# Four layer-end stages of a graph network: copy order, filler matmuls and two moved sums

**Profile.** The page is one execution under the profiler, slowest core; times in us unless marked ns, Lnnn a source line. Parts: engine busy times, 40 slices in busy tenths (PEclk is TensorE's granted clock), DMA queues, the critical chain, the costliest instruction groups (busy, mean ns, idle before and its releaser), DMA issues. The chain is left out here.

```text
span 11357.6 us, 448599 instructions
## 1 busy us (share of the span) xinstructions
PE 8424.3 (74%) x151642; PEld 7144.0 (63%) x151643; DVE 8642.5 (76%) x21889; ACT 6261.6 (55%) x14808; POOL 5061.4 (45%) x5203
## 2 busy tenths in 40 slices
PE   6444444288989988996776787778877788777877
PEld 6444444288877768886656667557675576655865
DVE  6776676578889999997675785966868758678367
ACT  0222222179977768996205436965359763588410
POOL 1777777734420001111461570743716527356057
PEclk8555555589999999998998888989999998899999
DMA  6655553269989979996976997969989689897997
GB/s 219 188 180 180 177 166 89 63 244 330 332 272 259 258 215 304 322 323 215 323 266 260 280 269 295 317 212 292 275 290 316 208 304 278 275 320 252 363 330 259
DMA packets 1297725, 2929.43 MB, mean 258 GB/s; under 512 B 381368, under 2 KB 925682, under 8 KB 1272400
## 3 DMA queue, kind: packets, MB, share of 16 engines
q1 hardware_dynamic: 956540, 1976.18, 50.5%
q0 software_dynamic: 296704, 823.09, 24.5%
q10 hardware_dynamic: 44116, 125.96, 3.9%
HBM read 1753.54 MB, written 1104.99 MB: 252 GB/s over the span
## 5 line engine op out<-in xcount | busy, mean ns | idle before, releaser
L574 POOL DMA_INDIRECT rows_s<-place_rec,place_index x1568 | 1523.0, 971 | 530.9 <-issue 515.0
L665 PE MATMUL place_slot_ps<-place_runs,place_oh_turned 50*128 50x100 f32 x3136 | 728.4, 424 | 1073.1 <-ACT place_oh_turned L613 1030.9
L2955 POOL DMA_INDIRECT hop_x<-cols_all,hop_index x864 | 986.8, 1142 | 1020.5 <-ACT hop_index L2962 751.9
L665 PEld LDWEIGHTS place_slot_ps<-place_runs,place_oh_turned 50*128 50x128 f32 x3136 | 683.0, 327 | 1103.7 <-issue 1091.7
L2971 ACT ACTIVATE hop_parts<-hop_x,mask 128x64 f32<-128x64 f32 x5184 | 1258.5, 334 | 3.5 <-DMA hop_x<-cols_all,hop_index 3.3
L3018 PEld LDWEIGHTS hop_sums_ps<-hop_parts,hop_onehot 128*128 128x128 bf16 x18144 | 586.7, 97 | 644.1 <-issue 643.7
L1853 POOL DMA_DIRECT2D cm_onehot<-hot_d x288 | 152.7, 530 | 1776.1 <-POOLq L107 977.3
L3018 PE MATMUL hop_sums_ps<-hop_parts,hop_onehot 128*128 128x64 bf16 x18144 | 687.5, 192 | 326.5 <-DVE hop_parts L3000 319.8
L2760 POOL DMA_INDIRECT mask_cols<-cols_all,mask_index x432 | 432.3, 1001 | 796.0 <-ACT mask_index L2784 683.8
L2757 POOL DMA_INDIRECT mask_cols<-cols_all,mask_index x432 | 672.2, 1556 | 255.9 <-ACT mask_index L2784 168.1
L622 ACT COPY place_rec<-keys 128x32 f32 (+1 forms) x98 | 21.5, 219 | 1313.2 <-DMA place_rec<-in_e 1265.0
(11 more groups left out here) (492 smaller groups left out, 28661.7 us busy)
## 6 DMA issues: line engine op xcount, KB each, us to landing
cols_all<-att_in_rows SPq DMA_DIRECT2D x216, 896.0 KB
mask_onehot<-hot_s SPq DMA_DIRECT2D x108, 1792.0 KB
cols_all<-hop_in_rows SPq DMA_DIRECT2D x216, 896.0 KB
hop_onehot<-hot_s SPq DMA_DIRECT2D x864, 224.0 KB
rows_all<-blank SPq DMA_DIRECT2D x72, 1808.0 KB
ct_u<-rows_all SPq DMA_DIRECT2D x288, 452.0 KB
cm_v<-rows_all SPq DMA_DIRECT2D x288, 448.0 KB
cm_onehot<-hot_d POOLq DMA_DIRECT2D x288, 448.0 KB
```

What stands on the lines that cost most here:

```text
L574: nc.gpsimd.indirect_dma_start(m.rows_s.rearrange("p n w -> (p n) w"), bass.IndirectOffsetOnAxis(index[:, j, t:t + 1], 0), rec[:, j, t, :] ...
L665: last = nc.tensor.matmul(slot_ps[b][:, t, 0:2 * NBK], oh_turned[:, b, t, :], runs[:, b, t, :], start=True, stop=True)
L2955: nc.gpsimd.indirect_dma_start(x[:, n, :, :].rearrange("p c f -> p (c f)"), None, table, bass.IndirectOffsetOnAxis(index[:, n:n + 1], 0)). ...
```

**Starting point.**

| what | value |
|---|---|
| median of 3 runs | 11342.69 us (11341.91 to 11349.52) |
| the profiled execution's own time | 11359.17 us |
| its span | 11357.6 us |
| mean granted TensorE clock | 0.854 |
| busy: TensorE, its weight loads | 8424.3 us (74%), 7144.0 us (63%) |
| busy: VectorE | 8642.5 us (76%) |
| busy: ScalarE | 6261.6 us (55%) |
| busy: GpSimd | 5061.4 us (45%) |

**Task.**

```python
mean_aggr = summed / jnp.maximum(deg, 1.0)[:, None]              # sage
out = mean_aggr @ w_l.T + x @ w_r.T + b
...
for l in range(N_LAYERS):                                        # hops
    f1 = relu(x[row] @ nb_W[l] + nb_b[l]); f2 = relu(x[col] @ self_W[l] + self_b[l])
    h = relu(concatenate([f1, f2], axis=1) @ att1_W[l] + att1_b[l])
    mask = ...; vals = mask * d_inv_sqrt[row] * d_inv_sqrt[col]
    x = segment_sum(vals[:, None] * x[col], row)
    out = out + x
...
msg = relu(concatenate([h[src], edge_attr]) @ W1 + b1) @ W2 + b2  # MLP
y = h + segment_mean(msg, dst)
return (y - mu) * rsqrt(var + EPS) * gamma + beta
```

**Patch.** In the layer heads VectorE copies the turned chunk k+2 before it waits for product k. In the sage output, the MLP head and the finish, TensorE issues four `keep_warm` pairs ahead of the first turn, and one pair after each turn and each product (the diff shows where), on a PSUM tile of their own. The sum of `out` into X moves from the MLP head to the end of GpSimd's part of the last hop (the MLP head still adds H, now on VectorE). The shift of X by beta moves from GpSimd in the finish to VectorE at the start of the MLP's sum stage.

```diff
 # stage_head, VectorE
                 for k, at in enumerate(parts):
+                    if k + 2 < ROUNDS:
+                        keep(k + 2)
                     dve.wait_ge(outer, k + 1)
...
                                             ALU.subtract).then_inc(rest, 1)
-                    if k + 2 < ROUNDS:
-                        keep(k + 2)
                     if k > 0:
                         last(k - 1)
 # stage_sum, VectorE
                 if pair is not None:
                     nc.vector.tensor_tensor(m.X[:], m.X[:], b2(m.b_l1[:], NB), ALU.add)
+                else:
+                    nc.vector.tensor_tensor(m.X[:], m.X[:], b2(m.beta3[:], NB), ALU.add)
 # stage_sage_out, TensorE (the same lines in stage_finish)
+                for _ in range(4):
+                    keep_warm(nc, m, warm)
                 turn(0)
                 for k in range(ROUNDS):
                     if k + 1 < ROUNDS:
                         turn(k + 1)
+                    keep_warm(nc, m, warm)
                     pe.wait_ge(turned_s, k + 1)
...
                     last.then_inc(done, 1)
+                    keep_warm(nc, m, warm)
 # stage_mlp_head, GpSimd
-                def add(k):
-                    nc.gpsimd.tensor_tensor(m.out[:, parts[k], :], m.out[:, parts[k], :], m.H[:, parts[k], :], ALU.add).then_inc(added, 1)
...
                 for k in range(ROUNDS):
-                    add(k)
-                    if k >= 5:
-                        scale(k - 5)
-                for k in range(ROUNDS - 5, ROUNDS):
                     scale(k)
 # stage_mlp_head, VectorE
                 def value(k):
-                    dve.wait_ge(added, k + 1)
-                    o.then(nc.vector.tensor_tensor(m.X[:, parts[k], :], m.X[:, parts[k], :], m.out[:, parts[k], :], ALU.add))
+                    o.then(nc.vector.tensor_tensor(m.X[:, parts[k], :], m.X[:, parts[k], :], m.H[:, parts[k], :], ALU.add))
 # stage_mlp_head, TensorE
+                for _ in range(4):
+                    keep_warm(nc, m, warm)
                 for k in range(ROUNDS):
                     turn(k)
+                    keep_warm(nc, m, warm)
                     if k >= 1:
                         product(k - 1)
+                        keep_warm(nc, m, warm)
                 product(ROUNDS - 1)
 # stage_hop, GpSimd (last is true for the third hop layer alone)
                 each12(pool, step, first=12)
+                if last:
+                    nc.gpsimd.tensor_tensor(m.X[:], m.X[:], m.out[:], ALU.add)
 # stage_finish
-                    dve.wait_ge(shifted, 1)
...
-                nc.gpsimd.tensor_tensor(m.X[:], m.X[:], b2(m.beta3[:], NB), ALU.add).then_inc(shifted, 1)
```

More of the change, by code:

```diff
@@ L2455, in stage_sage_out @@
         out_ps = [ctx.enter_context(nc.psum_tensor(f"so_out{j}", [P, 8, F], fp32)) for j in range(2)]
+        warm = ctx.enter_context(nc.psum_tensor("so_warm_ps", [P, 512], fp32))
         turned = ctx.enter_context(nc.sbuf_tensor("so_turned", [P, 2, STEP * P], fp32))
@@ L2543, in stage_mlp_head @@
 def stage_mlp_head(nc, m, parts3):
-    ctx, (order, oned, added, taken, centred, squared, relued, var_sem, std_sem, inverted, scaled, turned_ps, turned_s, done, whole, left_sem,
+    ctx, (order, oned, taken, centred, squared, relued, var_sem, std_sem, inverted, scaled, turned_ps, turned_s, done, whole, left_sem,
           mid, low) = stage(nc, ["mh_" + s for s in (
-              "order", "oned", "added", "taken", "centred", "squared", "relued", "var", "std", "inverted", "scaled", "turned_ps", "turned_s",
+              "order", "oned", "taken", "centred", "squared", "relued", "var", "std", "inverted", "scaled", "turned_ps", "turned_s",
               "done", "whole", "left", "mid", "low")])
@@ L2554, in stage_mlp_head @@
         out_ps = [ctx.enter_context(nc.psum_tensor(f"mh_out{j}", [P, 8, F], fp32)) for j in range(2)]
+        warm = ctx.enter_context(nc.psum_tensor("mh_warm_ps", [P, 512], fp32))
         turned = ctx.enter_context(nc.sbuf_tensor("mh_turned", [F + 1, 2, STEP * P], fp32))
@@ L2908, in _, with stage_hop @@
                 nc.vector.tensor_copy(rowsum, sums)
-def stage_hop(nc, m, name, mask, inv_root, acc):
+def stage_hop(nc, m, name, mask, inv_root, acc, last):
     ctx = Stage(nc)
@@ L3121, in build @@
                 stage_spread(nc, m, f"hop_in{l}", m.bits_d, m.table_d, col_part3, m.cols_all)
-                stage_hop(nc, m, f"hop{l}", mask, inv_root, m.H[:])
+                stage_hop(nc, m, f"hop{l}", mask, inv_root, m.H[:], l == LAYERS - 1)
         with ExitStack() as mlp:
@@ L3182, in stage_finish @@
 def stage_finish(nc, m, inverse, out):
-    ctx, (order, meant, turned_ps, turned_s, done, valued, centred, squared, var_sem, std_sem, inverted, scaled, gained, shifted, ready,
+    ctx, (order, meant, turned_ps, turned_s, done, valued, centred, squared, var_sem, std_sem, inverted, scaled, gained, ready,
           stored) = stage(nc, ["fin_" + s for s in (
               "order", "meant", "turned_ps", "turned_s", "done", "valued", "centred", "squared", "var", "std", "inverted", "scaled",
-              "gained", "shifted", "ready", "stored")])
+              "gained", "ready", "stored")])
     ROUNDS = NB // STEP
@@ L3194, in stage_finish @@
         out_ps = [ctx.enter_context(nc.psum_tensor(f"fin_out{j}", [P, 8, F], fp32)) for j in range(2)]
+        warm = ctx.enter_context(nc.psum_tensor("fin_warm_ps", [P, 512], fp32))
         turned = ctx.enter_context(nc.sbuf_tensor("fin_turned", [W, 2, STEP * P], fp32))
```

**Predicted.** Short stages between the large loops, where all engines meet, were taken to pass gains and losses to the end: -33 - 24 - 6 + 6 + 1 = -56 us, so 11287, set at 11290 for clock risk; range 11266 to 11328 us.

**Outcome.** Faster: a run takes 0.96% less time than it did.

The changed kernel takes 11232.97 us (median of 4 runs, 11228.77 to 11235.56) against 11342.30 us before (4 runs, 11340.95 to 11349.52): 109 us less. The ratio is 0.9904, with a 95% interval of 0.9889 to 0.9918. The profiled execution took 11235.56 us (span 11234.0 us, mean clock 0.861).

The account below looks back on a forecast made before the run.

Parts of the forecast that it names:

- Layer heads, forecast 33 us: Three layer heads: TensorE's 15 waits for VectorE's copy, 38.7 us, all vanish; 6 us given back, 33 us gained.
- the term for the clock: Layer heads: gaps now let some matmuls run at the higher clock, so 6 us of the gain are given back.
- Fillers in the sage output, the MLP head and the finish, forecast 24 us: Fillers keep TensorE at 2.4 GHz instead of 1.2; over seven rounds 9 us gained in sage, 9 MLP head, 6 finish.
- The forecast's own rounds: Filled stages: a 4.3 us round falls to 3.2 us, bounded by VectorE, in the finish to 3.8; seven rounds.
- Moved sums, forecast 6 us gained and 7 lost: MLP head gains 6 us; GpSimd's sum costs the last hop 6 us, the other sum the MLP's sum stage 1 us.
- The strongest way to the other side: Clock stays at 1.2 GHz, fillers cost 32 us over 21 rounds, heads give back more: 11350 us; slower given 0.03.

**Why the prediction was wrong.**

The time was forecast as 11290 us, 52 us less than before; it is 11233, 109 us less, and below the forecast range of 11266 to 11328. The main cause of the measured outcome is the copy order in the three layer heads: alone it took 100 us off (11236.9 against 11336.7 us). About half of that is TensorE's waiting itself; the other half is the clock, which came up to its full level in the heads once TensorE's holes of 2.93 us were closed, so that a turn of seven blocks went from 1.70 to 0.93 us.

- **Layer heads, forecast 33 us, measured 92.6: the step that failed is the term for the clock.** The forecast said that TensorE's turn waits 38.7 us in 15 waits for VectorE's copy of the turned chunk and that all 15 vanish; then it gave back 6 us, because the gaps let some matmuls run at the higher clock. The waits came out nearly so: three of 1.18 us at the heads' start remain, while three of 2.93 us ahead of the last hidden product, which the forecast hadn't counted, go too, so 44.0 us of waiting were taken away. The term for the clock had the wrong sign. Before, short stretches of higher clock do stand beside the gaps (a turn of 0.95 us right behind a hole of 2.93), and the forecast took them for something that the gaps gave. But without the gaps the clock came up about 15 us into each head and stayed: TensorE's busy time in the three heads fell from 149.8 to 102.0 us, 47.8 us gained where 6 were given back. With the 44.0 us of waiting that makes 91.8 of the 92.6. Two runs show that the holes held the clock down. With the wait left in the kernel before and matmuls that nobody reads in the holes, the heads lost 46 us. With the new order and twelve holes of 2.03 us put back (24.4 us), the heads grew by 61.0 us.

- **Fillers in the sage output, the MLP head and the finish, forecast 24 us, measured 22.3 by the stretches of one trace each** (7.5, 9.8 and 5.0). The clock went from 0.50 to 1.00 in most of these stretches, as forecast, but that the sums agree is in part luck. The forecast's own rounds (4.3 us falling to 3.2, in the finish to 3.8, seven each) come to about 19 us, not 24. VectorE was to set the rounds; in the sage output TensorE did, without a gap, at 2.92 us. The stretches of the MLP head and the finish also hold what the moved sums changed there, and no run separates the two. Nor do fillers and clock go together in each execution. With everything but the copy order, the MLP head spent its first 13 us at 0.50 despite its fillers, and the kernel gained 11 us (0 to 21). With the heads' holes filled and no fillers in the sage output, that stage still ran at the full clock, and its stretch took 37.8 us, against 38.9 with fillers. Over the six profiles the median turn is 273 ns in five of six filled stages, and 417 or 421 ns in eleven of twelve unfilled ones.

- **Moved sums, forecast 6 us gained and 7 lost, measured 5.1 gained and 9.3 lost.** The MLP head starts earlier. In exchange GpSimd's sum of 6.81 us, now in the last hop, held one VectorE operation for 7.75 us, and the end of that hop came 6.9 us later; the shift by beta, now at the start of the MLP's sum stage, delayed that stage's first matmul by 2.4 us, where 1 us was forecast. These three are read from one trace of each kernel, not from runs of their own; the trace with everything but the copy order shows the 7.75 us again. The Trainium skill, in "SBUF — State Buffer", section "SBUF: two separate sides", says that a GpSimd operation and a VectorE operation with two SBUF inputs take a shared pair of ports for the whole instruction, so that the other one blocks; the operation of 7.75 us has two SBUF inputs, and the trace agrees that it ends only after GpSimd's sum. The Trainium skill, in the same section, gives the pair to whichever starts first; the recorded starts don't show that, for VectorE's is at 10338.48 us and GpSimd's at 10338.93.

- **The strongest way to the other side** was a clock that stays at half in the filled stages, so that the fillers only cost time, and heads that give back more than 6 us: 11350 us. It didn't come: the filled sage output ran at 1.00, and the heads gained by the clock. Only the MLP head's first 13 us, in the run with everything but the copy order, went that way.

**What to carry to other kernels.**

A wait of TensorE can cost more than its length: where the stage's matmuls run at half clock, ask what they would take at the full one if the wait were closed, and give that its own term and chance. In these heads, closing the wait by order alone needed no extra work and gave both terms; matmuls that nobody reads gave the clock, but not the wait. A long elementwise sum that is moved off one path can hold another engine elsewhere for its whole length, so ask what the other engine does there; putting it where that engine is idle, or cutting it into pieces, was not tried here.

**What the runs showed of the hardware.**

- **Busy is not enough to tell the clock.** In the sage output before, TensorE was 20.00 of 20 us busy, and so were its weight loads, at 0.50; in the first changed head it was 12.00 of 12 us busy, its weight loads 9.57, at 0.97. The Trainium skill, "TensorE: Matmul & The Clock Gate", section "Part 1: The HAM clock gate", says that half rate is the default and that activity releases it; the heads agree, the unfilled sage output at 0.50 doesn't by its busy share. What makes the difference stays open. Nor is an unfilled stage always slow: in the profile of the kernel before with the heads' holes filled, the sage output, which had no fillers there, had a median turn of 273 ns instead of 421:

```profile
L2475 PE MATMUL so_turn<-ident,sage_pair x49: 272/273/473, 5924.7 to 5939.4; 128*128 128x128 f32 x49
```

- **Over a long stretch the recorded clock didn't fit the matmuls.** The window 230 to 2160 us is the placing stage, untouched by any edit. Its columns are the stretch, its length, the busy time (records) of TensorE, its weight loads, VectorE, ScalarE and GpSimd, the granted clock, and the DMA's share and GB/s. Before:

```profile
230.00:2160.00 1930.00, 872.92 (x4679) 807.61 (x4680) 1384.43 (x5244) 488.11 (x683) 1454.06 (x1497) 0.50 0.52 156
```

The kernel before with the new copy order and holes put back into the heads:

```profile
230.00:2160.00 1930.00, 875.77 (x4692) 810.22 (x4692) 1386.77 (x5250) 488.40 (x683) 1453.40 (x1499) 1.00 0.52 156
```

The granted clock reads 0.50 in one and 1.00 in the other, while the stage's matmuls of 100 columns have the same median of 417 ns in both and TensorE's busy time differs by 3 us. A turn of 128 columns took 421 ns at half clock and 273 at the full one, so the 417 ns speak for half clock in both; that the record is what misled is argued from this, not shown. Hence the mean clock of that run (0.951 against 0.854) says nothing about the change. Three of the 19 runs of the kernel before read 0.947 instead of 0.854 to 0.858, with times inside the range of the others. The clock of the heads is therefore read here from the durations of their matmuls as well.
